# Sixteen-head cross-attention by groups of four heads instead of by tiles of 128 tokens

**Profile.** How to read it: one execution, slowest core, us unless ns; L and a number is a source line. 1 busy time by engine, 2 the same in 40 slices (tenths; PEclk the granted TensorE clock), 3 DMA queues, 4 the chain that set the end, 5 groups by cost and what they waited for, 6 DMA issues and landing times.

```text
span 282.5 us, 4329 instructions
## 1 busy us (share of the span) xinstructions
PE 228.3 (81%) x1264; PEld 161.0 (57%) x1264; DVE 162.6 (58%) x563; ACT 111.5 (39%) x210; POOL 91.5 (32%) x107
## 2 busy tenths in 40 slices
PE   0783279977999987899969998678999696999970
PEld 0362154434455762456744556455888595899960
DVE  3697740346745679377657365493866584255540
ACT  1101012332345433425423335335665354477730
POOL 4047200121301114301346025053362477145451
PEclk9998557999999999999997999999999979799996
DMA  6992000000000000000020007244010044223300
GB/s 210 414 424 114 0 0 2 0 0 0 0 2 0 2 0 2 0 0 0 2 76 0 0 19 206 71 115 112 26 62 25 5 139 131 74 79 95 81 14 0
DMA packets 9975, 17.68 MB, mean 63 GB/s; under 512 B 1857, under 2 KB 7621, under 8 KB 9698
## 3 DMA queue, kind: packets, MB, share of 16 engines
q1 hardware_dynamic: 7314, 8.18, 9.7%
q10 hardware_dynamic: 720, 5.55, 4.8%
q0 software_dynamic: 1920, 3.69, 4.1%
HBM read 12.01 MB, written 6.31 MB: 65 GB/s over the span
## 4 chain that ended last, share of the span: by engine, by line
PE 64%; DVE 20%; ACT 5%; issue 3%; POOL 3%; DMA 2%; SPq 0%; ACTq 0%; DVEq 0%; POOLq 0%
PE bank L893 56%; PE bank L903 6%; DMA pk<-pack 2%; POOL kblk L312 1%; DVE xn_c L633 1%; DVE sh L538 1%; DVE max L541 1%; DVE xn_d L633 1%; PE bank L949 1%; DVE st_B L622 1%; DVE st_A L622 1%; ACT pt L403 1%; DVE x_b L538 1%; POOL pn L368 1%; DVE xn_b L633 1%
## 5 line engine op out<-in xcount | busy, mean ns | idle before, releaser
L331 POOL DMA_INDIRECT out<-x_a x30 | 29.5, 982 | 40.4 <-DVE x_a L644 38.4
L893 PE MATMUL bank<-xt_b,w 128*128 128x512 f32 x64 | 36.4, 652 | 2.8 <-ACT oht L403 2.8
L893 PE MATMUL bank<-ht,w 128*128 128x512 f32 x64 | 33.2, 603 | 0.0
L403 ACT ACTIVATE ht<-bank,pk 128x512 f32<-128x512 f32 x32 | 21.9, 683 | 22.4 <-PE bank L893 22.3
L541 DVE TENSOR_REDUCE max<-bank 128x16 f32<-128x512 f32 x20 | 13.6, 681 | 21.9 <-PE bank L893 21.8
L381 POOL DMA_INDIRECT sorted_tokens<-row,pos x16 | 15.9, 991 | 16.9 <-DVE pos L658 12.4
L444 ACT ACTIVATE ex<-sh 128x512 f32<-128x512 f32 x16 | 10.1, 630 | 26.9 <-DVE sh L538 26.7
L893 PEld LDWEIGHTS bank<-vblk,pt 128*128 128x128 f32 x128 | 15.9, 193 | 3.5 <-ACT pt L403 2.0
L893 PEld LDWEIGHTS bank<-xt_b,w 128*128 128x128 f32 x64 | 11.6, 204 | 10.7 <-issue 7.9
L893 PE MATMUL bank<-vblk,pt 128*128 128x36 f32 x128 | 15.9, 270 | 1.6 <-ACT pt L403 1.6
L403 ACT ACTIVATE pt<-bank 128x512 f32<-128x512 f32 x20 | 11.8, 591 | 13.1 <-PE bank L903 13.1
(11 more groups left out here) (207 smaller groups left out, 510.7 us busy)
## 6 DMA issues: line engine op xcount, KB each, us to landing
slot_in<-sorted_tokens SPq DMA_DIRECT2D x30, 128.5 KB, 2.0
fc<-fc_in ACTq DMA_DIRECT2D x1, 2048.0 KB, 10.6
proj<-proj_in ACTq DMA_DIRECT2D x1, 2048.0 KB, 15.7
sorted_tokens<-empty_row SPq DMA_DIRECT2D x13, 128.5 KB
w<-w_in ACTq DMA_DIRECT2D x2, 512.0 KB, 5.7
x_a<-x_in SPq DMA_DIRECT2D x1, 768.0 KB, 7.8
cst<-consts SPq DMA_DIRECT2D x1, 695.0 KB, 6.7
pk<-pack SPq DMA_DIRECT2D x1, 577.0 KB, 5.4
```

Source lines behind the costliest of these rows:

```text
L331: nc.gpsimd.indirect_dma_start(out=out_rows, out_offset=bass.IndirectOffsetOnAxis(ap=down[:, r, D:].bitcast(U32), axis=0), in_=down[:, r, ...
L403: nc.scalar.activation(dst, src, func, **kw).then_inc(sem[ready], 1)
L893: return nc.tensor.matmul(dst, lhsT, rhs, start=start, stop=stop)
```

**Old kernel.**

- measured: 284.44 us median of 3 (284.2 to 287.08)
- profiled execution: span from first to last instruction: 282.5 us (its own time is not recorded apart from the three runs: 284.2, 284.44, 287.08 us)
- TensorE (PE) busy: 228.3 us, 81%, 1264 matmul instructions
- VectorE (DVE) busy: 162.6 us, 58%
- ScalarE (ACT) busy: 111.5 us, 39%
- GpSimd (POOL) busy: 91.5 us, 32%
- chain that ended last: PE 64%, DVE 20%, ACT 5%, issue 3%, POOL 3%, DMA 2%

**Reference program.**

```python
qh = _split_heads(q @ w_q.T + b_q)        # q = layernorm(x): (4, 16, 512, 8)
kh = _split_heads(k @ w_k.T + b_k)        # k = v = context: (4, 16, 32, 8)
vh = _split_heads(v @ w_v.T + b_v)
scores = jnp.einsum('bhqd,bhkd->bhqk', qh, kh) / jnp.sqrt(jnp.float32(d_k))
attn = jax.nn.softmax(scores, axis=-1)
out = jnp.einsum('bhqk,bhkd->bhqd', attn, vh)
out = out.transpose(0, 2, 1, 3).reshape(B, S, H * d)
return out @ w_o.T + b_o                  # x = x + this
```

**Modification.** Stage C goes over four groups of four heads instead of four tiles of tokens. The scores of group g are products of 32 rows of the queries (the rows of its four heads) against 32 rows of the keys, one for each tile of 128 tokens, and fill one 128x512 bank by group; the first three groups are issued together, tile by tile. The sums of the exponentials are now a reduction on VectorE, its reciprocal follows, and GpSimd multiplies the exponentials in place (`probs1`). Four transposes by group stay. The values product of a group has the values as its 32-column stationary side and all 512 tokens as its moving side, and writes 32 partitions of one shared bank, already transposed; so the division on the product, the out transpose and three of the four small evacuations go, and the output products and the residual are done once by step. The block-diagonal keys are a quarter as wide and built in one GpSimd instruction instead of four.

```diff
-VW = H0 * HD1 + H0
+VW = H0 * HD1
-        kblk1 = sb("kblk1", [P, NB, H1, KEYS])
+        kblk1 = sb("kblk1", [P, NB, H0, KEYS])
...
 GpSimd
-                for b in range(NB):
-                    last = nc.gpsimd.tensor_tensor(kblk1[:, b], spread(key1[:, b * KEYS:(b + 1) * KEYS], 1, H1),
-                                                   spread(C["head16"], 2, KEYS), ALU.mult)
+                nc.gpsimd.tensor_tensor(kblk1[:], spread(key1[:].rearrange("p (b k) -> p b k", b=NB), 2, H0),
+                                        spread(spread(head_in[:], 1, NB), 3, KEYS), ALU.mult).then_inc(
...
+                def probs1(*groups):
+                    for g in groups:
+                        pool.wait_ge(sem["inv_ready1"], NG1 * c + g + 1)
+                        nc.gpsimd.tensor_tensor(heads(ex1[:, g % 2], NJ * H0), heads(ex1[:, g % 2], NJ * H0),
+                                                spread(inv1[:, g % 2], 2, KEYS), ALU.mult).then_inc(sem["probs_ready1"], 1)
...
+                probs1(0, 1)
                 if a is not None:
                     pool.wait_ge(sem["inv_ready0"], a + 1)
                     nc.gpsimd.tensor_tensor(heads(pn0[:], NJ * H0), heads(ex0[:], NJ * H0), spread(inv0[:], 2, KEYS),
                                             ALU.mult).then_inc(sem["probs_ready0"], 1)
                     if a == 0:
                         prepare_values1()
+                probs1(2)
+                spare(0, 1, 2, 3, 8, 9)
+                probs1(3)
+                if a is not None:
                     rstd_of(SB, a, "B")
                     if a + 1 < NB:
                         rstd_of(SA, a + 1, "A")
-                spare(0, 1, 2, 3, 8, 9)
...
 ScalarE
-                out_t1(0)
                 probs_t1(2)
                 hidden(6)
                 spare(5)
-                out_t1(1)
                 probs_t1(3)
                 hidden(7)
                 spare(6)
-                out_t1(2)
+                out_t1()
                 spare(7)
...
-                out_t1(3)
...
 VectorE
-                def normalise1(j):
+                def sums1(g):
+                    dve.wait_ge(sem["exp_ready1"], NG1 * c + g + 1)
+                    link(reduce(sum1[:, g % 2], heads(ex1[:, g % 2], NJ * H0), ALU.add), "C")
+                    nc.vector.reciprocal(inv1[:, g % 2], sum1[:, g % 2]).then_inc(sem["inv_ready1"], 1)
...
                     tt(heads(sh0[:], NJ * H0), scores, spread(max0[:], 2, KEYS), ALU.subtract).then_inc(
                         sem["shift_ready0"], 1)
+                sums1(0)
+                sums1(1)
+                if A:
...
                 softmax1(2)
                 spare(4)
-                normalise1(0)
                 softmax1(3)
-                normalise1(1)
+                sums1(2)
                 spare(5)
                 if A:
...
                     norm_stats(SB, a, "B", 1.0, LN_EPS, xb[:, a % 2])
-                    if a + 1 < NB:
-                        norm_stats_a(a + 1)
-                residual1(0)
+                sums1(3)
+                if A and a + 1 < NB:
+                    norm_stats_a(a + 1)
                 if CC and DD and d % GB == GB - 1:
                     slot_starts()
                     slot_experts()
                     slot_rows(d // GB)
-                normalise1(2)
...
                 if A:
                     argmax0()
-                residual1(3)
+                residual1()
...
 TensorE
+                    for j in range(NJ):
+                        for g in groups:
+                            own = slice(g * P // NG1, (g + 1) * P // NG1)
+                            last = mm(bank[group_bank[g]][:, cols(j)], q1[own, cols(j)], flat(kblk1[own, c]))
...
+                def probs_t1(g):
                     if CC:
-                        pe.wait_ge(sem["exp_ready1"], NJ * c + j + 1)
-                        transposes(bank[tile_bank[j]], ex1[:, j % 2], NG1, "pt_psum1")
+                        pe.wait_ge(sem["probs_ready1"], NG1 * c + g + 1)
+                        transposes(bank[group_bank[g]], ex1[:, g % 2], NJ, "pt_psum1")
...
+                    pe.wait_ge(sem["pt_ready1"], NG1 * c + g + 1)
+                    last = mm(bank[PV][g * P // NG1:(g + 1) * P // NG1, :], vblk1[:, c, g], pt1[:, g])
...
+                def out1():
                     if CC:
-                        pe.wait_ge(sem["ot_ready1"], NJ * c + j + 1)
-                        mm(bank[tile_bank[j]][:, OUT], ot1[:, j % 2], A1["o1"]).then_inc(sem["out_psum1"], 1)
+                        pe.wait_ge(sem["ot_ready1"], c + 1)
+                        for j in range(NJ):
+                            last = mm(bank[OUT1][:, cols(j)], ot1[:, cols(j)], A1["o1"])
+                        last.then_inc(sem["out_psum1"], 1)
...
-                scores1(0)
-                scores1(1)
+                scores1(0, 1, 2)
                 down0(2)
...
-                scores1(2)
                 spare(3)
                 up0(4)
                 down0(3)
...
                 probs_t1(1)
                 scores1(3)
                 spare(4)
+                down0(4)
                 values1(0)
-                down0(4)
...
-                out_t1(0)
                 values1(1)
                 probs_t1(2)
...
-                out1(0)
-                out_t1(1)
+                down0(5)
                 values1(2)
-                down0(5)
                 probs_t1(3)
                 spare(6)
                 up0(7)
-                out1(1)
-                out_t1(2)
                 values1(3)
...
                 down0(6)
-                out1(2)
-                out_t1(3)
+                out1()
```

More of the change, by code:

```diff
@@ L65 @@
 NG1 = H1 // H0
-VW = H0 * HD1 + H0
-PV, OT, OUT = slice(0, NG1 * VW), slice(144, 272), slice(272, 400)
+VW = H0 * HD1
 LOGITS0, OHT = slice(0, NJ * E0), slice(SEQ // 2, SEQ)
@@ L136, in build @@
         key1 = sb("key1", [P, P])
-        kblk1 = sb("kblk1", [P, NB, H1, KEYS])
+        head_in = sb("head_in", [P, H0])
+        kblk1 = sb("kblk1", [P, NB, H0, KEYS])
         vblk1 = sb("vblk1", [P, NB, NG1, VW])
@@ L176, in build @@
         q1 = sb("q1", [P, SEQ])
-        max1, inv1 = (sb(n, [P, 2, H1]) for n in ("max1", "inv1"))
+        max1, sum1, inv1 = (sb(n, [P, 2, NJ * H0]) for n in ("max1", "sum1", "inv1"))
         sh1, ex1 = (sb(n, [P, 2, SEQ]) for n in ("sh1", "ex1"))
@@ L181, in build @@
         val1 = sh1[:, 1].rearrange("p (b n) -> p b n", b=NB)
-        pt1 = sb("pt1", [P, 2, SEQ])
-        o1, ot1 = (sb(n, [P, 2, P]) for n in ("o1", "ot1"))
+        pt1 = sb("pt1", [P, NG1, SEQ])
+        ot1 = sb("ot1", [P, SEQ])
         eq1, cd1 = (sb(n, [P, NJ, E1]) for n in ("eq1", "cd1"))
@@ L222, in build @@
         out_rows = out.rearrange("b t d -> (b t) d")
-        tile_bank = [5, 6, 7, 1]
+        group_bank = [5, 6, 7, 1]
+        PV, OUT1 = 5, 6
         def pipeline(step):
@@ L310, in prepare_layer1 @@
                 pool.wait_ge(sem["key1_ready"], 1)
-                for b in range(NB):
-                    last = nc.gpsimd.tensor_tensor(kblk1[:, b], spread(key1[:, b * KEYS:(b + 1) * KEYS], 1, H1),
-                                                   spread(C["head16"], 2, KEYS), ALU.mult)
-                last.then_inc(sem["kblk1_ready"], 1)
+                nc.gpsimd.tensor_tensor(kblk1[:], spread(key1[:].rearrange("p (b k) -> p b k", b=NB), 2, H0),
+                                        spread(spread(head_in[:], 1, NB), 3, KEYS), ALU.mult).then_inc(
+                    sem["kblk1_ready"], 1)
             def prepare_values1():
@@ L320, in prepare_values1 @@
                     last = nc.gpsimd.tensor_tensor(
-                        vblk1[:, b, :, 0:H0 * HD1].rearrange("p c (h d) -> p c h d", h=H0),
+                        vblk1[:, b].rearrange("p c (h d) -> p c h d", h=H0),
                         val1[:, b].rearrange("p (c h d) -> p c h d", c=NG1, h=H0),
@@ L336, in step @@
             def step(a, b, c, d):
+                def probs1(*groups):
+                    if c is None:
+                        return
+                    for g in groups:
+                        pool.wait_ge(sem["inv_ready1"], NG1 * c + g + 1)
+                        nc.gpsimd.tensor_tensor(heads(ex1[:, g % 2], NJ * H0), heads(ex1[:, g % 2], NJ * H0),
+                                                spread(inv1[:, g % 2], 2, KEYS), ALU.mult).then_inc(sem["probs_ready1"], 1)
                 def spare(*tiles):
@@ L348, in step @@
                 if c is not None:
-                    pool.wait_ge(sem["x_ready1"], NJ * c)
+                    pool.wait_ge(sem["x_ready1"], c)
                     nc.gpsimd.tensor_tensor(xcb[:], xc[:], spread(A1["bo1"], 1, NJ), ALU.add).then_inc(
@@ L439, in hidden, with exp1, out_t1 @@
                                  ACT.Relu, bias=A1["b1"][:, k:k + 1])
-                def exp1(j):
+                def exp1(g):
                     if CC:
```

(74 more changed lines are left out.)

**Outcome.** The kernel now needs 10.9% more time.

The changed kernel took 316.8 us (median of 4, 314.6 to 325.0) beside 284.6 us for the kernel before: 1.109 times, 95% interval 1.101 to 1.116. The ratio is that of the means of the fast executions, without the one of 325.0 us at a granted clock of 0.847. It is 32 us slower; its profiled execution has a span of 315.0 us (own time 316.7 us) and a mean granted TensorE clock of 0.870, beside 0.938 before.

What follows compares the result with a forecast made beforehand. Stage C's steps were taken as set by TensorE and the chains feeding its fixed order: 284.4 + 6 (fourth) + 4 (third) + 2 (fifth, sixth) - 1 (first) = 295 us, less a third for overstated waits: 291 us, range 281.5 to 297.

Steps and rivals of the forecast that it cites:

- a longer road from exponential to transposes: Stage C: reduction 0.69 us, reciprocal 0.25 us and GpSimd multiplication 1.05 us come between, 2.0 us four times a step.
- the sixth step at 1 us: Sixth step: 1 us slower, as the TensorE savings cover most of the longer road there.
- one other result: Attention 0's rstd (1.01 us), expected behind GpSimd's last multiplication; it feeds the normalised rows on the critical chain.
- a values product of 512 columns: Stage C on TensorE: four such products should cost about the 0.98 us each that they replace.
- 32-row scores would overlap: Stage C on TensorE: products on different row groups may overlap, estimated at 1.7 us of some 3.9 us a step.
- the delay of the first transposes: Fourth step: first transposes about 2.3 us later, with sums of groups 0 and 1 queued behind attention 0's maximum and subtraction.
- the fifth, also put at 1 us: Fifth step: 1 us slower, as the TensorE savings cover most of the longer road there.
- 6 and 4 us for the fourth and third steps: Estimated losses: 6 us for the fourth step, 4 us for the third, which has no routing beside it.
- the deduction of a third: Taken off because hand-carried waits overstate, as the engines have slack behind them: from 295 us to 291 us.
- the first step: Gives back about 1 us: the keys' 4.17 us on GpSimd become one instruction, attention 0's reciprocal then nearly the limit.

**Why the direction was right and the size far too small.**

The prediction said slower, 291 us (range 281.5 to 297), and 316.8 us were measured. The mechanism that it named, a longer road from exponential to transposes, is the main cause. Its sum was 7 us where 32 us were lost, because the sum had no term for TensorE's clock behind a wait, put the sixth step at 1 us, and charged GpSimd's multiplication to nothing but the road and one other result.

**The main cause.** The change puts a sum and a reciprocal on VectorE and a multiplication on GpSimd (0.69, 0.25 and 1.05 us) between the exponential and the transposes that TensorE's fixed order has in front of other stages' work. TensorE stood 21.6 us before transposes, waiting for GpSimd. With just this road added to the kernel before, all its old products kept, it took 318.0 us (one execution), as slow as the changed kernel's 316.8 us. With sums and multiplication left out of the changed kernel it took 285.2 us, 1.003 times the kernel before (0.999 to 1.008). So the road and the work on it are the loss.

**Right as far as shown: the new products are not dearer.** The prediction put a values product of 512 columns at the price of the four 36-column products that it replaces (0.98 us). It took 1.04 us at full clock. It guessed that 32-row scores would overlap and save 1.7 us a step; 24 instructions for three groups took 1.17 us and the fourth group's eight, alone, 1.15 us, so the three groups overlap; together that is 2.3 us instead of some 3.9 us, a saving of 1.6 us. The Trainium skill, in TensorEngine Tiling (Array Packing), section Tiling Modes, says that tiles operate independently and that different tiles can execute weight loads and matmuls in parallel. The trace agrees for the three row groups. Yet none of this reached the end: with sums and multiplication left out the time was that of the kernel before, though that one also normalises (8.7 us of VectorE). By its steps this kernel gained 2.3 us in the fifth step and lost 1.1 us in the fourth, 1.8 us in the sixth and 1.3 us behind it. In the sixth step TensorE waited 1.70 us for an exponential where it had waited 0.57 us (rows below: first the kernel before, then this one), and the mean granted clock of the step was 0.86 instead of 1.00. Whether that is all of the lost saving is not settled.

```profile
200.84 0.66 PE L903 MATMUL bank<-cst,ex 128*128 128x128 f32 x4 [0.57 <-ACT ex L444]
...
199.96 0.66 PE L882 MATMUL bank<-cst,ex 128*128 128x128 f32 x4 [1.70 <-ACT ex L445]
```

**Right: the delay of the first transposes.** The prediction said about 2.3 us later in the fourth step. Counted from the start of the scores, they came at 6.56 us before (119.97 to 126.53 us) and at 8.55 us in the changed kernel (124.55 to 133.10 us), 2.0 us later.

**Wrong: the clock was not in the sum.** The prediction priced every wait by its length alone, and so the products behind it at their durations at full clock. In the changed kernel the granted clock is 0.50, the level of 1.2 GHz, after TensorE stood still for 3.29, 3.07 and 4.83 us before the first transposes of three steps, and it stayed there until about 145, 185 and 233 us. Putting dummy products into those waits and four others, with the waits left about as long as they were, took the time from 316.8 to 302.7 us (beside 284.6 and 282.9 us for the kernel before) and the mean granted clock from 0.87 to 0.93. The low clock is thus worth 12 to 14 us of the 32, a cost of its own. The Trainium skill, in TensorE: Matmul & The Clock Gate, section Part 1: The HAM clock gate, says that the array's clock is gated at half rate when TensorE has been idle and at full rate when it is busy; the traces agree with the two levels, and with the order, idle first, then half clock on busy products. Not every wait of this length did it: after 2.05 us in the third step and 2.47 us in the fourth the clock stayed at 1.00.

**Wrong: the sixth step at 1 us.** It cost 12.6 us (34.7 to 47.3 us), the largest item, and the fifth, also put at 1 us, cost 3.9 us. The prediction took the removed products to cover the longer road there. The rows of the sixth step show three waits of TensorE for the multiplication, and behind the first two of them about 14 us at half clock (21 us in the whole step, none in the kernel before):

```profile
222.86 1.11 PE L906 MATMUL bank<-cst,ex 128*128 128x128 f32 x4 [4.83 <-POOL ex L343]
...
234.73 0.66 PE L906 MATMUL bank<-cst,ex 128*128 128x128 f32 x4 [1.92 <-POOL ex L343]
...
241.18 0.66 PE L906 MATMUL bank<-cst,ex 128*128 128x128 f32 x4 [0.93 <-POOL ex L343]
```

With the transposes freed from the multiplication the step took 39.5 us, with dummy products in the waits 41.5 us.

**Wrong: GpSimd taken as idle time to be had.** It was 32% busy, and the prediction charged its 1.05 us only to the road and to attention 0's rstd. Its queue is in order: a multiplication that waits for its sum holds back results, sorted rows and rstd of other stages. Where the transposes did not wait for the multiplications, having them in the queue still made the kernel 1.068 instead of 1.019 times the kernel before (302.6 us beside 282.9 us, and 288.7 us beside 283.5 us), 14 us. The clearest place is behind the sixth step: stage D's rstd stood behind eight entries of the queue, and TensorE idled 5.26 us. VectorE's sums alone are the step from 1.003 to 1.019.

**Size of a part that was named.** The last sum behind attention 0's statistics was foreseen as part of 6 and 4 us for the fourth and third steps; they cost 10.0 and 5.9 us. Moving that sum ahead of the residual gave 11 to 12 us in all (304.4 us beside 282.9 us for the kernel before), part of it by a half-clock stretch that no longer occurred.

**Wrong: the deduction of a third.** The prediction lowered its 295 us to 291 us because waits carried overstate. Here they understated, as a wait costs its length and then the slower clock behind it.

**Not shown: the first step.** The keys were built in one instruction of 1.15 us instead of 4.17 us, and the first two steps ended 1.3 us earlier (1 us was predicted). But 1.0 us of this was there before GpSimd began on the keys, and other kernels with the same short key work ended these steps between 1.3 us earlier and 0.9 us later than the kernel before. The agreement may be chance.

The parts overlap: the dummy products, the earlier sum and the freed transposes gave 12 to 14, 11 to 12 and 12 to 14 us, which is more than 32 us together. Each of them also removes low clock (82 us at half clock became 42, 56 and 63 us), some of which another one would remove too.

**What to carry to other kernels.**

A product form that saves TensorE's time can be worth nothing, or less, if it moves work from after the last product onto the road in front of transposes that TensorE runs in a fixed order: count the engines between a result and the next product, and what stands behind that product in the queue. Price a new wait of TensorE of some microseconds twice, by its length and by the busy products behind it at half clock, from rows of the kernel that show such a stretch. An engine that is 32% busy is not free for a job that waits in the middle of its queue; look for what stands behind it.

**What the runs showed of the hardware.**

Dummy bf16 products of 512 columns, with one live row each, were enough to keep the granted clock at 1.00 through the fourth step and the first part of the sixth, and so made the kernel 12 to 14 us faster while doing nothing. In the changed kernel the third step's first transposes waited 2.05 us and the clock stayed at 1.00, its last transposes waited 2.47 us and it fell; in the fourth step the last transposes waited 2.47 us as well and it stayed at 1.00. So the length of the wait alone does not decide, and what else does, no run here settles. A single group of 32-row float32 scores products (8 instructions) took 1.15 us, no less than the 0.98 us (half of 1.96 us for two) of the full-row product that covers as many columns; three groups side by side took the same time as one.
